# Opening of a two-layer kernel: the separate loading block merged into the first mixture

### What does this kernel compute?

```python
x = L0_attn_x                                        # (2, 2048, 128)
x = x + 0.5 * _L0_ffn_ref(_layernorm(x), router_w, router_b, expert_w, expert_b)
x = x + _L0_attn_ref(_layernorm(x), ...)             # softmax attention
...                                                  # mixture again, top-2 mixture, gated delta, top-2 mixture

def _L0_ffn_ref(x, router_w, router_b, expert_w, expert_b):
    logits = xt @ router_w + router_b
    probs = softmax(logits)
    gate, idx = max(probs), argmax(probs)            # one of 8 experts for a row
    out_all = einsum('th,ehd->ted', xt, expert_w) + expert_b
    return gate * out_all[idx]
```

### What does the change do?

The loading block goes. Its parts become a class `Opening`, whose pieces are called from inside the first mixture, each at a place in an engine's order. Each group of rows has its own semaphore, and the front makes a group's statistics itself. SyncE issues row groups 0 and 2, ScalarE 1 and 3; the expert weights and the attention weights are issued by ScalarE behind them, the small biases by SyncE behind the 16 transfers of `bdiag`. `bdiag` is now zeroed ahead of the square roots.

```diff
 def vector_stats(self, chain, g):
     if not self.known and g < self.groups:
+        if self.opening is not None:
+            chain.eng.wait_ge(self.opening.x_loaded[g], 16)
         row_stats(...).then_inc(self.var_ready, 1)
...
 # Router.vector_front, loop over groups
             self.vector_next(dve, chain, g + 2)
             if g + 1 < self.groups:
                 low(g + 1)
+            if g == 0 and self.opening is not None:
+                self.opening.vector_router(dve)          # waits for the router's weights
             add_bias(g)
+            if g == 0 and self.opening is not None:
+                self.opening.vector_split(dve)           # low part of the expert weights
...
 def gpsimd_front(self, pool):
+    if self.opening is not None:
+        self.opening.gpsimd_constants()
+    self.nc.gpsimd.memset(self.bdiag[:], 0.0).then_inc(self.diag_zero, 1)
     self.gpsimd_rstd(pool)
-    self.nc.gpsimd.memset(self.bdiag[:], 0.0).then_inc(self.diag_zero, 1)
...
+class Opening:
+    def sync_rows(self, sp):
+        self.load_rows(sp, 0)
+        self.load_rows(sp, 2)
+    def scalar_loads(self, act):
+        self.load_rows(act, 1)
+        act.dma_start(W.rw[:], A["L0_ffn_router_w"]).then_inc(self.router_loaded, 16)
+        self.load_rows(act, 3)
+        act.dma_start(W.rb[:], A["L0_ffn_router_b"].partition_broadcast(P)).then_inc(self.router_loaded, 16)
+        act.dma_start(self.ew[:].rearrange("p (e d) -> p e d", d=D),
+                      A["L0_ffn_expert_w"].rearrange("e h d -> h e d")).then_inc(self.ew_loaded, 16)
+        for n, w in enumerate(("wq", "wk", "wv")):
+            act.dma_start(self.wraw[:, n, :], A[f"L0_attn_{w}"]).then_inc(self.w_loaded, 16)
+    def scalar_split(self, act):
+        act.wait_ge(self.ew_loaded, 16)
+        self.nc.scalar.activation(self.W.ewh[:], self.ew[:], ACT.Copy).then_inc(self.high, 1)
+    def scalar_turned(self, act):                        # five copies
+        act.wait_ge(self.turned, 1)
...
+    def vector_turned(self, dve):                        # wql, wkl
+        dve.wait_ge(self.constants, 2 + E)
+        dve.wait_ge(self.high, 4)
...
+    def tensor_turns(self, pe):                          # five turns of weights and biases
+        pe.wait_ge(self.b_loaded, 16 * 7)
+        pe.wait_ge(self.w_loaded, 16 * 3)
...
 # first_mixture
             ro.vector_front(dve, chain)
+            opening.vector_turned(dve)
             ro.vector_top1(dve, chain)
...
+            opening.sync_rows(sp)
             ro.sync_bias(sp, A["L0_ffn_expert_b"])
+            opening.sync_biases(sp)
             for layer in ahead:
                 layer.load(sp)
...
+            opening.scalar_loads(act)
+            opening.scalar_split(act)
             ro.scalar_front(act)
+            opening.scalar_turned(act)
             ro.scalar_exp(act)
...
             ro.tensor_front(pe)
+            opening.tensor_turns(pe)
+            opening.tensor_first(pe)                     # waits for the expert weights' low part
             experts(0, 0)
+            opening.tensor_second(pe)                    # waits for wql, wkl
             experts(0, 1)
             ro.tensor_coef(pe)
...
 # build
-        with (nc.sbuf_tensor("ew", ...) as ew, ..., nc.Block() as block):
-            ...                                          # the whole loading block
+        opening = Opening(...)
+        first_mixture(nc, "mix1", ..., opening=opening)
```

More of the change, by code:

```diff
@@ L96, in __init__ @@
         self.nc, self.X, self.mv, self.ident, self.psum, self.banks, self.known = nc, X, mv, ident, psum, banks, known
+        self.opening = None
         self.tiles = X.shape[1]
@@ L326, in logits @@
         def logits(g):
+            if g == 0 and self.opening is not None:
+                self.opening.tensor_router(pe)
             pe.wait_ge(self.xT_ready, g + 1)
@@ L336, in logits @@
             ins.then_inc(self.logits_ready, 1)
+        if self.opening is not None:
+            self.opening.tensor_constants(pe)
         for g in range(min(2, self.groups)):
@@ L359, in tensor_bias, with __init__, load_rows, sync_biases @@
                               self.bdiag[:, g * GW:(g + 1) * GW], start=True, stop=True).then_inc(self.bias_ready, 1)
-def first_mixture(nc, name, X, ident, psum, W, A, ahead=None):
+class Opening:
+    def __init__(self, sb, sem, nc, X, W, A, ident, neg_half, psum):
+        self.nc, self.X, self.W, self.A, self.ident, self.neg_half, self.psum = nc, X, W, A, ident, neg_half, psum
+        self.ew, self.wraw = sb("ew", [P, E * D]), sb("wraw", [P, 3, D])
+        self.b1raw, self.b2raw = sb("b1raw", [E * FC, P]), sb("b2raw", [E, D])
+        self.x_loaded = [sem(f"x_loaded{g}") for g in range(GROUPS)]
+        self.router_loaded, self.w_loaded, self.ew_loaded, self.b_loaded = (
+            sem("router_loaded"), sem("w_loaded"), sem("ew_loaded"), sem("b_loaded"))
+        self.constants, self.ident_zero = sem("consts_ready"), sem("ident_zero")
+        self.turned, self.high, self.low = sem("w_turned"), sem("w_high"), sem("w_low")
+    def load_rows(self, eng, g):
+        rows = self.A["x"].rearrange("(t p) d -> p t d", p=P)
+        tiles = slice(g * GT, (g + 1) * GT)
+        eng.dma_start(self.X[:, tiles, :], rows[:, tiles, :]).then_inc(self.x_loaded[g], 16)
+    def sync_rows(self, sp):
+        self.load_rows(sp, 0)
+        self.load_rows(sp, 2)
+    def sync_biases(self, sp):
+        W, A = self.W, self.A
+        for dst, src in ((self.b1raw[:], A["L1_ffn_b1"].rearrange("e (c p) -> (e c) p", p=P)), (self.b2raw[:], A["L1_ffn_b2"]),
+                         (W.bq[:], A["L0_attn_bq"].unsqueeze(1)), (W.bk[:], A["L0_attn_bk"].unsqueeze(1)),
+                         (W.bvb[:], A["L0_attn_bv"].partition_broadcast(P)), (W.gw[:], A["L1_ffn_gate_w"]),
+                         (W.gb[:], A["L1_ffn_gate_b"].partition_broadcast(P))):
+            sp.dma_start(dst, src).then_inc(self.b_loaded, 16)
+    def scalar_loads(self, act):
+        W, A = self.W, self.A
+        self.load_rows(act, 1)
[10 more added lines that the diff above has]
+    def scalar_turned(self, act):
+        W, a_ = self.W, self.nc.scalar
+        act.wait_ge(self.turned, 1)
+        a_.activation(W.b1T[:], self.psum[:, 2, 0:E * FC], ACT.Copy)
+        a_.activation(W.b2T[:], self.psum[:, 2, E * FC:E * FC + E], ACT.Copy)
+        for n, h in enumerate((W.wqh, W.wkh, W.wv)):
+            a_.activation(h[:], self.psum[:, 3, n * D:(n + 1) * D], ACT.Copy).then_inc(self.high, 1)
+    def gpsimd_constants(self):
+        g_ = self.nc.gpsimd
+        g_.memset(self.ident[:], 0.0).then_inc(self.ident_zero, 1)
+        g_.wait_ge(self.ident_zero, 1)
+        g_.affine_select(self.ident[:], self.ident[:], [[-1, P]], ALU.not_equal, 1.0, base=0,
+                         channel_multiplier=1).then_inc(self.constants, 1)
+        g_.memset(self.neg_half[:], -0.5).then_inc(self.constants, 1)
+        for e in range(E):
+            g_.memset(self.W.rank[:, e:e + 1], float(E - e)).then_inc(self.constants, 1)
+    def vector_router(self, dve):
+        dve.wait_ge(self.router_loaded, 32)
+    def vector_split(self, dve):
+        dve.wait_ge(self.high, 1)
+        self.nc.vector.tensor_tensor(self.W.ewl[:], self.ew[:], self.W.ewh[:].bitcast(F32), ALU.subtract).then_inc(self.low, 1)
+    def vector_turned(self, dve):
+        W = self.W
+        dve.wait_ge(self.constants, 2 + E)
+        dve.wait_ge(self.high, 4)
+        for n, (h, l) in enumerate(((W.wqh, W.wql), (W.wkh, W.wkl))):
+            self.nc.vector.tensor_tensor(l[:], self.psum[:, 3, n * D:(n + 1) * D], h[:].bitcast(F32), ALU.subtract).then_inc(self.low, 1)
+    def tensor_constants(self, pe):
+        pe.wait_ge(self.constants, 1)
+    def tensor_router(self, pe):
+        pe.wait_ge(self.router_loaded, 32)
+    def tensor_turns(self, pe):
+        pe.wait_ge(self.b_loaded, 16 * 7)
+        pe.wait_ge(self.w_loaded, 16 * 3)
+        self.nc.tensor.transpose(self.psum[:, 2, 0:E * FC], self.b1raw[:], self.ident[0:E * FC, 0:E * FC])
+        self.nc.tensor.transpose(self.psum[:, 2, E * FC:E * FC + E], self.b2raw[:], self.ident[0:E, 0:E])
+        for n in range(3):
+            ins = self.nc.tensor.transpose(self.psum[:, 3, n * D:(n + 1) * D], self.wraw[:, n, :], self.ident[:])
+        ins.then_inc(self.turned, 1)
+    def tensor_first(self, pe):
+        pe.wait_ge(self.low, 1)
+    def tensor_second(self, pe):
+        pe.wait_ge(self.low, 3)
@@ L369, in first_mixture @@
+def first_mixture(nc, name, X, ident, psum, W, A, ahead=None, opening=None):
     with ExitStack() as ctx:
@@ L371, in first_mixture @@
         sem = Semaphores(ctx, nc, name)
-        ro = Router(ctx, sem, nc, name, X, W.mv, ident, psum, W.rank, W.rw[:], W.rb[:], biases=True, known=True)
+        ro = Router(ctx, sem, nc, name, X, W.mv, ident, psum, W.rank, W.rw[:], W.rb[:], biases=True, known=opening is None)
+        ro.opening = opening
         coef = ro.coef
@@ L419, in _ @@
```

(13 more changed lines are left out.)

### Where does the old version spend its time?

How to read it: one execution, slowest core, us unless ns; L and a number is a source line. 1 busy time by engine, 2 the same in 40 slices (tenths; PEclk the granted TensorE clock), 3 DMA queues, 4 the chain that set the end, 5 groups by cost and what they waited for, 6 DMA issues and landing times. The chain is left out here.

```text
span 732.6 us, 14708 instructions; the slowest of 8 cores (728.6 to 732.6 us)
## 1 busy us (share of the span) xinstructions
PE 599.5 (82%) x5633; PEld 490.2 (67%) x5633; DVE 511.9 (70%) x1240; ACT 452.5 (62%) x1069; POOL 187.1 (26%) x241
## 2 busy tenths in 40 slices
PE   0795779999986959999999999888965647567896
PEld 0764668999876648787787778676743636545675
DVE  3678867787746787667778776954469982356795
ACT  1264566767632555888988888655567942234894
POOL 0366740000003473111101110346151010023640
PEclk9997999999995885999999999979988567866999
DMA  4160020000000600311101110000000001051121
GB/s 102 39 196 2 16 99 2 0 2 1 0 2 22 211 1 1 119 58 57 35 25 58 58 57 1 0 1 1 0 3 3 5 4 33 4 166 37 45 43 44
DMA packets 23574, 28.50 MB, mean 39 GB/s; under 512 B 3592, under 2 KB 17744, under 8 KB 22224
## 3 DMA queue, kind: packets, MB, share of 16 engines
q1 hardware_dynamic: 20960, 26.73, 11.8%
q10 hardware_dynamic: 2544, 0.83, 0.5%
HBM read 25.11 MB, written 2.44 MB: 38 GB/s over the span
## 5 line engine op out<-in xcount | busy, mean ns | idle before, releaser
L931 DVE TENSOR_TENSOR ffn_hl<-ffn_hf,ffn_hh 128x512 fp32r<-128x512 f32 x160 | 121.8, 795 | 46.6 <-ACT ffn_hh L1046 44.8
L1040 ACT ACTIVATE ffn_hf<-psum,b1T 128x512 f32<-128x512 f32 x160 | 108.5, 685 | 29.6 <-PE psum L75 26.4
L1046 ACT ACTIVATE ffn_hh<-ffn_hf 128x512 fp32r<-128x512 f32 x160 | 95.6, 623 | 0.0
L75 PE MATMUL psum<-ffn_xh,ffn_w1l 128*128 128x512 f32 x160 | 64.8, 405 | 0.0
L75 PE MATMUL psum<-ffn_xh,ffn_w1h 128*128 128x512 f32 x152 | 62.5, 412 | 2.4 <-DVE ffn_hl L931 2.2
L75 PE MATMUL psum<-ffn_hh,ffn_w2l 128*128 128x512 f32 x160 | 63.2, 395 | 0.0
L605 DVE TENSOR_TENSOR attn_pTl<-psum,attn_pTh 128x512 fp32r<-128x512 f32 x64 | 42.3, 684 | 29.4 <-ACT attn_pTh L701 29.4
L75 PE MATMUL psum<-ffn_hh,ffn_w2h 128*128 128x512 f32 x152 | 60.9, 401 | 1.1 <-DVE ffn_hl L931 1.1
L75 PE MATMUL psum<-ffn_xl,ffn_w1h 128*128 128x512 f32 x152 | 61.1, 402 | 0.0
L75 PE MATMUL psum<-ffn_hl,ffn_w2h 128*128 128x512 f32 x152 | 59.5, 392 | 0.0
L701 ACT ACTIVATE attn_pTh<-psum 128x512 fp32r<-128x512 f32 x64 | 36.8, 598 | 29.0 <-PE psum L767 28.7
(11 more groups left out here) (466 smaller groups left out, 1544.8 us busy)
## 6 DMA issues: line engine op xcount, KB each, us to landing
ffn_coef_rows<-coef_scratch SPq DMA_DIRECT2D x8, 1024.0 KB, 5.6
gd_expert_w<-in_L_ffn_w_dram SPq DMA_DIRECT2D x9, 256.0 KB, 7.1
expert_w<-in_L_ffn_w_dram SPq DMA_DIRECT2D x2, 1024.0 KB, 13.0
expert_w<-in_L_ffn_w_dram SPq DMA_DIRECT2D x8, 256.0 KB, 5.1
ffn_coef_rows<-coef_scratch SPq DMA_DIRECT2D x8, 256.0 KB, 3.7
X<-in_x_dram SPq DMA_DIRECT2D x4, 256.0 KB, 7.8
tap_highs<-attn_tap_high SPq DMA_DIRECT2D x4, 256.0 KB, 2.4
tap_lows<-attn_tap_low SPq DMA_DIRECT2D x4, 256.0 KB, 2.8
```

What stands on the lines that cost most here:

```text
L75: ins = pe_nc.tensor.matmul(out, a, b, start=(start and n == 0), stop=(stop and n == 2), skip_group_check=skip)
L931: nc.vector.tensor_tensor(hl[:, n % 2, c, :], hf[:, c, :], hh[:, n % 2, c, :].bitcast(F32), ALU.subtract)\
L1040: nc.scalar.activation(hf[:, c, :], psum[:, HB[c], :], ACT.Relu, bias=W.b1T[:, e * FC + c:e * FC + c + 1]).then_inc(hf_ready, 1)
L1046: nc.scalar.activation(hh[:, n % 2, c, :], hf[:, c, :], ACT.Copy).then_inc(hh_ready, 1)
```

### What were the times without the change?

| | before |
|---|---|
| time, median of 2 | 734.09 us |
| profiled execution: its own time | 734.38 us |
| its span, slowest core (all cores) | 732.6 us (728.6 to 732.6) |
| busy share of the span: PE, DVE, ACT, POOL | 82%, 70%, 62%, 26% |
| the four row transfers, 256 KB each | 7.8 us from issue to landing (median) |
| TensorE busy in the first 19 us | 1.2 us |

### What happened to the run time?

Faster: a run takes 1.1% less time than it did.

The changed kernel takes 726.7 us (median of 7 runs) beside 734.32 us for the kernel before in the same session. The ratio is 0.9893, 95% interval 0.9879 to 0.9908: 7.9 us faster (6.8 to 8.9); the two medians are 7.6 us apart. The forecast was 728.6 us, 5.5 us faster.

A forecast was written before the change was run, and what follows sets the result against it. The prediction took the load, then ScalarE's in-order work ahead of its first copy, to bound the first 40 us. Net 8.8 - 2.3 - 1.0 = 5.5 us, so 734.1 - 5.5 = 728.6 us, range 724 to 733.5.

The forecast's parts named there:

- this mechanism: First 40 us: the change removes the wait for the last row group, 4.36 us of statistics ahead of everything, the block's end.
- Rows come first in two queues, so groups 0 and 1 can be normalised and turned while the rest lands.: During the load: row transfers lead both queues, so work on the first two groups overlaps the remaining landing; no separate size.
- ScalarE is the gate, behind the expert weights' high half.: Before the first copy: ScalarE works in order, and the high half, which ended at 12.81 us, stands ahead of that copy.
- The high half ends again near 12.8 us, so 8.8 us are gained.: Start of the front: the same bytes must land, so the first copy moves from 21.57 to 12.8 us, 8.8 us gained.
- 2.3 us of VectorE's work inside the front are paid whole.: Inside the front: one group's statistics (1.1 us) and the expert weights' low half (1.19 us) count whole, 2.3 us given back.
- Turning the weights behind the logits, and VectorE's wait for the copies, cost 1.0 us.: Behind the logits: turns of 0.9 us plus small ones, and VectorE's wait before its top-1 chain, partly slack; 1.0 us lost.
- Nothing later takes it back.: Stages after the front: the net 5.5 us gain reaches the end, since all later stages follow in order.
- The feared change of the granted clock: Later stages: a change of the granted clock could shift the rest by 2 or 3 us either way.

### Why the time fell by 7.9 us where 5.5 were forecast

The main cause of the gain is the merge: the first mixture's front no longer waits for a loading block to end. With the merge but the old order of transfers the kernel gained 6.6 us (ratio 0.991, 0.9878 to 0.9942); with the block kept and only the new order and waits by group, 1.4 us (0.9981, 0.9964 to 0.9998), and there the first rows were being worked on at 5.6 us while the front's first copy still came at 19.6. The whole change gained 7.9 us (ratio 0.9893; medians 726.7 and 734.32 us). The merge as run includes an early zeroing of a matrix, worth 1.2 us inside the front, as told below.

The prediction named this mechanism and its direction, and 726.7 us lies in its range of 724 to 733.5. Its terms were less good: three of them missed, each to the side of too small a gain, by 1.3, 2.0 and 0.4 us. As measured they give 10.1 - 0.33 - 0.6 = 9.2 us at the end of the stage, where the forecast had 5.5. Point by point, where "the front" is the stretch from ScalarE's first copy of turned rows to the last of the router's logits:

- *"Rows come first in two queues, so groups 0 and 1 can be normalised and turned while the rest lands."* Held in the main. VectorE's first statistics start at 5.55 us instead of 11.72, and the first group is normalised by 9.53 us (medians over cores of a profiled execution, here and below). What ran while the rows landed was mostly the statistics: on core 0 the fourth group had landed by about 9.3 us (7.4 us behind its issue at 1.85), and the first group was normalised from 8.69 and turned from 9.95, the second normalised from 10.91.
- *ScalarE is the gate, behind the expert weights' high half.* Held: the high half ends at 11.69 us, the first copy starts at 11.75, and with the high half moved behind two groups the first copy started at 10.94 us.
- *The high half ends again near 12.8 us, so 8.8 us are gained.* 1.3 us too small. The prediction put it where it had been, and with it the first copy. In the profiled execution the gain was 10.1 us, from 21.82 to 11.75 (9.7 against a second execution of the kernel before). The step took the landing of the weights for what set 12.8 us. In the kernel before it was ScalarE itself: its 13 issues of transfers and a table load of 1.28 us ran until 11.75 us on core 6, though the weights had landed 7.8 us after an issue at 0.74, near 8.5. The change leaves ScalarE 8 issues, done at 8.0 us; now it does wait for the landing, until 10.76 us on core 0. From the kernel before, core 6, the first and the last issue, the table load, and the transfer of the weights with its time to landing:

```profile
0.74 0.48 ACTq L2968 DMA_DIRECT2D ew<-in_L_ffn_expert_w_dram  x1
...
9.85 0.57 ACTq L2980 DMA_DIRECT2D b2raw<-in_L_ffn_b_dram  x1
10.46 1.28 ACT L2982 ACT_TABLE_LOAD   x1 [10.46 <-issue]
```

```profile
ew<-in_L_ffn_expert_w_dram ACTq DMA_DIRECT2D x1, 512.0 KB, 7.8
```

- *2.3 us of VectorE's work inside the front are paid whole.* This is the step that failed: the front (first copy to last logits) grew by 0.33 us, from 11.18 to 11.51. Two things were missed. The first is a saving, the larger part: in the kernel before, GpSimd zeroed the bias matrix for 1.80 us just as VectorE normalised the third group, and one instruction took 1.75 us instead of 0.34 on every core, the group of four 2.32 instead of 1.10. The change moves that zeroing ahead of the front. With this zeroing, and the bias transfers that wait for it, taken out of the front of the kernel before, the front shrank to 9.96 us, so it had cost 1.22 us. Against that clean front the added work cost 11.51 - 9.96 = 1.55 us of 2.3. The second is slack: the low half of the expert weights (1.22 us), moved to where VectorE idles, won only 0.39 us. That leaves 11.12 - 9.96 = 1.16 us, about the length of one group's statistics, so those seem to be paid nearly in full and the low half for a third; a run without the statistics in the front, which would show it, was not made. How much of the 1.22 us reaches the end isn't shown either: with the zeroing early 0.8 us of it was left at the coefficients' turn, and the spans were 0.7 us shorter with a standard error near 0.5.
- *Turning the weights behind the logits, and VectorE's wait for the copies, cost 1.0 us.* The sign is right, the size 0.4 us too large. From last logits to the coefficients' turn it was 4.5 us in both executions of the kernel before and is 5.1: 0.6 us. VectorE's coefficients are ready 2.2 us later behind the logits than before (4.97 instead of 2.75 us), but TensorE's turn also stands behind 12 expert products, which came last on every core before. In the changed kernel the coefficients come last on four cores, where TensorE waits 0.3 to 0.6 us for them, and the products on the other four. With the turns of the weights taken forward, on the four cores that did not then wait for biases, the coefficients were ready 1.8 us sooner and turned only about 0.3 us sooner.
- *Nothing later takes it back.* Nearly. At the coefficients' turn the changed kernel's profiled execution is 9.3 and 8.5 us ahead of two executions of the kernel before, and at the end its median core is 9.15 and 8.1 us ahead of theirs, so 0.1 to 0.4 us is lost on the way. Over several executions the median core gains 7.7 us (722.0 beside 729.7 us); the rest is how executions vary. The feared change of the granted clock is there on some cores, in attention, the next stage. The windows below are of attention's first 15 us, in the kernel before (core 6) and after (core 0, 9 us earlier). Columns: window and its length, busy time (instructions) of each engine, granted clock, DMA share, GB/s.

```profile
65.00:70.00 5.00, 0.66 (x3) 0.66 (x4) 4.22 (x24) 0.00 (x0) 2.62 (x5) 0.51 0.00 2
70.00:75.00 5.00, 3.92 (x17) 3.34 (x16) 4.80 (x23) 2.17 (x4) 2.53 (x4) 0.50 0.00 0
75.00:80.00 5.00, 5.00 (x33) 4.28 (x32) 4.38 (x11) 4.02 (x7) 1.90 (x2) 0.97 0.00 0
```

```profile
56.00:61.00 5.00, 0.75 (x4) 0.72 (x4) 4.28 (x24) 0.00 (x0) 2.62 (x5) 0.63 0.01 2
61.00:66.00 5.00, 3.92 (x17) 3.37 (x16) 4.83 (x23) 2.17 (x4) 2.53 (x4) 0.50 0.00 0
66.00:71.00 5.00, 5.00 (x29) 4.05 (x28) 3.82 (x10) 3.50 (x6) 1.88 (x2) 0.84 0.00 0
```

In both, TensorE has under 0.8 us of work in the first 5 us and runs at the lower of its levels (0.50, 1.2 GHz) in the next 5. On core 0 after, the clock falls and returns about 1 us later within its stage than on core 6 before. On these two cores the low stretch lasts about 10 us. It lasts more than 13 us on four of the changed kernel's eight cores, and on one of eight in each of the two executions of the kernel before. Core 4, the same 2 us of the stage, before and after:

```profile
75.25:77.25 2.00, 2.00 (x16) 1.82 (x15) 1.63 (x3) 1.98 (x4) 1.49 (x2) 1.00 0.00 0
66.40:68.40 2.00, 2.00 (x8) 1.51 (x8) 1.11 (x2) 1.07 (x2) 1.49 (x2) 0.51 0.00 0
```

TensorE does 8 matmuls there instead of 16. The four cores with the long low stretch end no later for it (719.0 to 721.8 us, the other four 720.6 to 724.4), so it isn't shown that this takes any of the gain back.

### What carries over to other kernels?

A block that loads and prepares costs more than its load: here everything behind its end waited for the slowest of five engines, and with the rows there at 5.6 us the first copy still came at 19.6. Let each consumer wait for its own piece, and look at what each engine's fixed order then puts ahead of the first consumer. When work moves to another place, look also at what stops colliding there: an instruction whose longest run is five times its median is a cost that a sum of typical durations doesn't see. And work added to an engine is paid only where the engine has no slack: a hold-up of 1.1 to 1.2 us cost 1.2 us beside one group and 0.4 beside the next. A gain inside one stage need not reach the end: there it must be looked for again.

### What did the runs show of the hardware?

- A VectorE normalising instruction (float32, SBUF to SBUF, 128x128) takes 0.34 us alone. In the kernel before it took 1.75 us on all eight cores where it started 0.14 us behind a GpSimd zeroing of 1.80 us, and it ended 0.1 us behind the zeroing. With the zeroing moved away none was over 0.35 us, and with another zeroing put in beside the fourth group of rows one took 1.66 us. Adding the router's bias from PSUM during that one took its usual 0.18 us. The Trainium skill, page "SBUF — State Buffer", section "Who interferes with whom", says that VectorE in a 2-port mode and GpSimd share a pair of ports and that the one that comes second "**fully blocks** (not throttle)"; these rows agree that the later one stands still for nearly the whole of the earlier. That the normalising instruction runs in such a mode, no row shows.
- Issuing transfers is work for the issuing engine: on core 6 of the kernel before, ScalarE's 13 issues took 0.45 to 2.27 us each and lasted until 10.42 us. The Trainium skill, page "DMA: Bandwidth & Descriptors", section "Issuing engines are not separate DMA queues", calls the sequencer's time "usually small relative to the DMA itself". For one transfer the rows agree: 0.48 us to issue the expert weights, 7.8 us until they landed. But thirteen issues in a row added up to 9.7 us and outlasted that landing at about 8.5 us.
- The expert products behind the front start slow, and on most cores become fast while the engine is kept busy: on core 0 of the changed kernel they take 0.63 us each and start 0.43 us apart up to 26.08 us, and take 0.39 us, 0.23 apart, from 26.79. On core 6 of the kernel before, all twelve are slow; on its core 5 the last five are fast. So the same twelve products hold the coefficients' turn back by 3.8 to 4.9 us behind the last logits. The granted clock in the profile reads 1.00 in this whole stretch (0 to 40 us), so for the first microseconds of a kernel that column doesn't tell the pace of TensorE.
